# Block exponents and scales of the weights made per group of two or four chunks instead of per chunk

## What was changed

Exponents and scales are made by one instruction each for a group of chunks: 0 and 1, 2 and 3, 4 to 7, and 8 to 11. The block maxima remain one instruction per chunk, and a table says in which unit (`8 * k + n`) each maximum, exponent and pair of scales is made. Before, chunk c had its maximum in unit 12 + 4c (with 8 units more for c of 8 and above), and the exponent and the scales in the two units behind it. GpSimd's first multiply now waits for the scales of the chunk's group.

```diff
+        W_GROUPS = ((0, 2), (2, 4), (4, 8), (8, WCH))
+
+        def groups_by(c):
+
+            return sum(c0 <= c for c0, _ in W_GROUPS)
...
             def weight_scaled(c):
-                gp.wait_ge(wam_done, c + 1)
+                gp.wait_ge(wam_done, groups_by(c))
...
-            def weight_scales(c, n):
-                if n == 0:
-                    if c % 4 == 0:
-                        ve.wait_ge(ld_wf[c // 4], 16)
-                    block_max("wa", w_am[:, c, :, :], wf[:, c, :])
-                elif n == 1:
-                    block_exponent("wa", w_am[:, c, :, :])
-                elif n == 2:
-                    block_scales("wa", w_am[:, c, :, :], done=wam_done)
+            def weight_max(c):
+                if c % 4 == 0:
+                    ve.wait_ge(ld_wf[c // 4], 16)
+                block_max("wa", w_am[:, c, :, :], wf[:, c, :])
+
+            def group(c0, c1):
+                return w_am[:, c0:c1, :, :].rearrange("p c s n -> p s c n")
+
+            W_OPS = {12: ("max", 0), 13: ("max", 1), 14: ("exponent", 0), 15: ("scales", 0),
+                     20: ("max", 2), 21: ("max", 3), 22: ("exponent", 1), 23: ("scales", 1),
+                     24: ("max", 4), 26: ("max", 5), 28: ("max", 6), 29: ("max", 7),
+                     30: ("exponent", 2), 31: ("scales", 2),
+                     40: ("max", 8), 44: ("max", 9), 48: ("max", 10), 50: ("max", 11),
+                     52: ("exponent", 3), 53: ("scales", 3)}
+
+            def weight_scales(u):
+
+                op, i = W_OPS.get(u, (None, 0))
+                if op == "max":
+                    weight_max(i)
+                elif op == "exponent":
+                    block_exponent("wa", group(*W_GROUPS[i]))
+                elif op == "scales":
+                    block_scales("wa", group(*W_GROUPS[i]), done=wam_done)
...
                     hs = 2 * k + n // 4
-                    if chunk(hs, 3) is not None:
-                        weight_scales(chunk(hs, 3), n % 4)
+                    weight_scales(UNITS * k + n)
```

## The program it belongs to

```
x = x + xattn(layernorm(x), ctx, mask, mask, Wq, bq, Wk, bk, Wv, bv)    # 8 batches, 16 heads, 128 x 256
x = x + ffn(layernorm(x), w_gate, w_up, w_down)                        # 256 -> 1024 -> 256

def _quantize_mx(x, ebits, mfrac, emax_elem, max_norm):                 # blocks of 32 along the last axis
    xb = x.reshape(shp[:-1] + (shp[-1] // 32, 32))
    amax = jnp.max(jnp.abs(xb), axis=-1, keepdims=True)
    sexp = jnp.floor(jnp.log2(jnp.where(amax == 0, 1.0, amax))) - emax_elem
    scale = jnp.exp2(jnp.clip(sexp, -127.0, 127.0))
    return (_quantize_elem(xb / scale, ebits, mfrac, max_norm) * scale).reshape(shp)

gate = q_act(x) @ q_w(w_gate).T ; up = q_act(x) @ q_w(w_up).T
out = q_act(silu(gate) * up) @ q_w(w_down).T
```

## Baseline

| | |
|---|---|
| time, median of 3 runs | 232.51 us (232.26 to 233.82) |
| the profiled execution, its own time | 232.58 us |
| its span | 230.7 us |
| VectorE (DVE) busy | 193.3 us, 84% |
| TensorE (PE) busy | 155.2 us, 67% |
| GpSimd (POOL) busy | 147.5 us, 64% |
| ScalarE (ACT) busy | 128.4 us, 56% |
| VectorE busy in 80 to 100, 100 to 120, 120 to 140, 140 to 160 us | 19.0, 19.1, 18.1, 18.2 us |
| batches 3, 4, 5, 6, from their first `max_group` to that of the next | 15.5, 15.2, 15.9, 13.9 us |

### Profiler output for the unedited kernel

How to read it: one execution, slowest core, us unless ns; L and a number is a source line. 1 busy time by engine, 2 the same in 40 slices (tenths; PEclk the granted TensorE clock), 3 DMA queues, 4 the chain that set the end, 5 groups by cost and what they waited for, 6 DMA issues and landing times.

```text
span 230.7 us, 4090 instructions
## 1 busy us (share of the span) xinstructions
PE 155.2 (67%) x1365; PEld 60.9 (26%) x1368; DVE 193.3 (84%) x346; ACT 128.4 (56%) x250; POOL 147.5 (64%) x183
## 2 busy tenths in 40 slices
PE   1734389872886787776768777683885657657384
PEld 0111144431222232221222322121121214334253
DVE  7576399898699998999899799979656999899950
ACT  3433110653586678785688797783785226445242
POOL 4146016866177579778867447899943678977870
PEclk9985555996599979999799999998599559999889
DMA  5679999931736811111101121011212100000002
GB/s 162 172 202 286 292 217 201 284 104 40 204 82 182 258 32 36 31 42 31 28 27 32 29 50 31 26 33 29 52 28 55 41 6 5 21 23 23 23 26 68
DMA packets 21876, 20.27 MB, mean 88 GB/s; under 512 B 4744, under 2 KB 20512, under 8 KB 21856
## 3 DMA queue, kind: packets, MB, share of 16 engines
q1 hardware_dynamic: 20224, 18.49, 31.3%
q0 software_dynamic: 624, 0.93, 1.4%
q10 hardware_dynamic: 1008, 0.60, 1.3%
HBM read 10.96 MB, written 2.56 MB: 59 GB/s over the span
## 4 chain that ended last, share of the span: by engine, by line
DVE 25%; PE 25%; issue 16%; POOL 11%; ACT 9%; DMA 7%; ACTq 1%; POOLq 1%; SPq 1%
DVE negmax L910 10%; PE o_bank L1258 7%; ACT probs L774 6%; PE s_bank L1231 5%; POOL qk_p L570 4%; PE r_bank L1208 4%; DMA sg<-sg 3%; PE o_bank L1179 2%; DVE xn L1024 2%; DMA fill_d<-wf 2%; DMA den_c<-att_d 2%; DVE probs L1033 2%; DVE w_am L949 1%; PE o_bank L1281 1%; DVE w_am L942 1%
## 5 line engine op out<-in xcount | busy, mean ns | idle before, releaser
L910 DVE TENSOR_REDUCE negmax<-r_bank 128x4 f32<-128x1024 f32 x64 | 77.3, 1212 | 8.3 <-PE r_bank L1208 8.3
L774 ACT ACTIVATE probs<-s_bank 128x512 f32<-128x512 f32 x112 | 60.6, 593 | 25.7 <-PE s_bank L1231 25.6
L1258 PE MATMUL o_bank<-probs,v_s 128*9 128x256 f32 x512 | 43.6, 415 | 8.0 <-ACT probs L774 6.2
L1231 PE MATMUL s_bank<-qs,ks 64*128 64x256 bf16 x224 | 23.7, 293 | 17.0 <-ACT probs L774 13.9
L1208 PE MATMUL r_bank<-ks,qs 64*128 64x256 bf16 x256 | 27.9, 301 | 5.6 <-DVE negmax L910 4.3
L1306 PE MATMUL r_bank<-qk_f,x_qt 128*128 128x512 bf16 x61 | 18.3, 437 | 13.4 <-DVE xn L1024 12.5
L501 POOL TENSOR_TENSOR qk_r<-wf,w_am 128x512 f32<-128x512 f32 x12 | 13.4, 1118 | 11.9 <-DVE w_am L957 11.9
L728 ACT ACTIVATE sg<-r_bank 128x512 f32<-128x512 f32 x16 | 9.6, 597 | 15.8 <-PE r_bank L1306 15.8
L507 POOL TENSOR_TENSOR qk_r<-qk_r 128x512 f32<-128x512 f32 x12 | 15.3, 1273 | 4.1 <-DVE qk_r L1017 4.1
L560 POOL TENSOR_TENSOR cs<-xn,probs 128x512 f32<-128x512 f32 (+1 forms) x8 | 13.3, 1668 | 6.6 <-DVE probs L957 6.6
L509 POOL TENSOR_TENSOR qk_r<-qk_r 128x512 f32<-128x512 f32 x12 | 15.4, 1286 | 0.9
(11 more groups left out here) (122 smaller groups left out, 324.3 us busy)
## 6 DMA issues: line engine op xcount, KB each, us to landing
ks<-qk_p SPq DMA_DIRECT2D x23, 128.0 KB, 2.8
qs<-qk_p SPq DMA_DIRECT2D x23, 128.0 KB, 2.5
att_d<-o_sb SPq DMA_DIRECT2D x32, 36.0 KB
xs<-in_x SPq DMA_DIRECT2D x4, 256.0 KB, 4.7
cs<-in_ctx SPq DMA_DIRECT2D x4, 256.0 KB, 4.5
wf<-in_L_ffn_w_gate SPq DMA_DIRECT2D x1, 1024.0 KB, 15.2
wf<-in_L_ffn_w_up SPq DMA_DIRECT2D x1, 1024.0 KB, 17.3
wf<-in_L_ffn_w_down SPq DMA_DIRECT2D x1, 1024.0 KB, 5.9
```

What stands on the lines that cost most here:

```text
L774: act.activation(probs[:, u % PR, :, :], s_room(b, n, e).rearrange("p (i t) -> p i t", t=T), ACT.Exp, scale=1.0 / SQRT_HD).then_inc(exp_do ...
L910: ve.tensor_reduce(negmax[:, b % 2, th, :, 2 * g:2 * g + 2], r_bank[m % 2][:, :, :].rearrange("p e (i s) -> p e i s", s=S), op=ALU.max, ax ...
L1231: last = pe.matmul(s_room(b, n, e)[:, T * i2:T * (i2 + 1)], ks[rows, 2 * h4 + i2, cols_of(b, 128, 128 * sh)], qs[rows, 2 * h4 + i2, cols_o ...
L1258: last = pe.matmul(o_bank[g // 2][32 * j:32 * j + HD + 1, T * (g % 2):T * (g % 2 + 1)], v_s[:, TH * b + sh, H2 * e + 2 * g + i2, :], probs ...
```

## A guess before measuring

VectorE was taken as the busiest engine in the attention batches: 1.9 + about 1 - 0.3 = 2.6 us saved, 0.4 of it (1.0 us) reaching the end, plus a little near 150 us, giving 231.2 us, range 228.8 to 233.3.

## Measured

New time over old: 1.0091, so slower.

| | before | after |
|---|---|---|
| time, median of all executions timed in turn | 233.74 us (12) | 235.31 us (12) |
| ratio of the times, 95% interval | | 1.0091 [1.0057, 1.0125] |
| the profiled execution: its own time, its span | 232.58, 230.7 us | 235.7, 233.9 us |
| VectorE busy | 193.3 us, 84% | 192.4 us, 82% |

The change made the kernel slower by 0.9%. A second comparison on another occasion gave 1.0078 [1.0016, 1.0140]. The ratios leave out disturbed executions, those more than 1.5% above the shortest of the same kernel, and the medians in this table take all of them, so the two need not agree in the third digit.

What follows compares the result with a forecast made beforehand.

Steps and rivals of the forecast that it cites:

- 24 small VectorE instructions are worth 2.6 us of VectorE time: Attention batches: 24 x 0.08 = 1.9 us, plus about 1 us of vanished waits, less 0.3 us for wider instructions.
- 0.4 of that reaches the end: Attention batches: about 0.4 of VectorE's saved work shortens the end, judged from batch 6; 0.4 x 2.6 is 1.0 us.
- the moved block maxima are about even between the batches: Moving maxima makes batch 3 heavier and batches 4 and 7 lighter; the effect was put at about even.
- the loads come in time: The loads of the weights land long before the earlier block maxima need them; no time was charged.
- the other 0.3 us, expected behind it: Crowded stretch near 150 us: a little more saving, as the last chunk's maximum and scales vanish there.
- a gain ahead of this wait is lost: Each batch waits for denominators coming back by DMA; a gain before that wait is lost; no separate size given.
- most of the exponent's 0.5 us was a wait on a GpSimd instruction which the next clamp would inherit: Without the exponent, the clamp meets the same GpSimd multiply; most of the wait moves and is not saved.
- the adverse way: GpSimd's first multiply moves under VectorE's mask and magic-number instructions: 0.4 us in eight chunks, 235 us; slower by over 1%: 0.10.

## Review

### Why the prediction was wrong

Forecast were 231.2 us and a small gain, 0.6% of the 232.5 us of the kernel before, on a chain of four steps: 24 small VectorE instructions are worth 2.6 us of VectorE time; 0.4 of that reaches the end; the moved block maxima are about even between the batches; the loads come in time. Measured was a loss of 0.9%, 235.3 us against 233.7 us for the kernel before in the same comparison. So 1.2 of the 4.1 us between forecast and measurement is the kernel before, which took longer there than in its first three runs.

**The main cause.** The loss has two parts, and only one of them belongs to the instructions that were changed. The larger part comes before them: in two pairs of traces the changed kernel was 2.8 and 2.2 us late when unit 12 began, behind which the first changed instruction runs, of 3.2 and 2.8 us between the spans. TensorE waited there for a small transfer, which landed 2.4 and 1.9 us later than in the kernel before; why it did is open (below). The smaller part is the change's own. The stretch from unit 12 to unit 63, which holds all of the changed instructions but those of the last chunk, took 98.0 us in both traces of the changed kernel against 97.6 and 97.4 us before. That is 0.5 us more, where the forecast had 1.0 us less; the other 0.3 us, expected behind it, did not show either, since the rest took 84.7 or 86.2 us in both kernels.

**The step that failed** is "moving maxima makes batch 3 heavier and batches 4 and 7 lighter: about even", together with GpSimd's earlier multiply, which the sum put at nothing and named only as a rival. In the mean of two traces each, batches 3 and 6, which got more maxima, grew by 1.1 and 0.4 us (15.0 to 16.1, 13.9 to 14.4 us). Of batches 4 and 7, which lost two each, 7 fell by 0.7 us (13.8 to 13.1 us, from unit 56 to 63) and 4 grew by 0.3 us (15.4 to 15.7 us). That is 1.1 us lost over these four batches, savings included; batches 2 and 5 gave back 0.7 us, and 0.1 us went ahead of batch 2.

Two things are behind batch 4. Its lighter load met the early multiply: one mask instruction there started 0.08 us behind a multiply of GpSimd and took 1.27 in place of 0.42 us. With GpSimd's first multiply held back to its old unit, and all else of the change kept, batch 4 took 14.9 us and the stretch 97.2 us, 0.8 us less than in the changed kernel. And the batch also waits for denominators that come back by DMA: 0.3 and 1.3 us in the two traces of the kernel before, 1.0 and 1.8 us in the changed one, 1.6 us with the multiply held. The prediction itself said that a gain ahead of this wait is lost; it did not apply this to the maxima that it took out of batch 4. That this wait is what keeps the rest of the gain back is argued from these lengths and was not tested.

So of a forecast gain of 1.3 us 0.3 us came in with the multiply held, and the early multiply turned it into a loss of 0.5 us. Whether the missing 1.0 us is the maxima that were not even, or less than 0.4 of the saved work reaching the end, no run separates.

**What the maxima alone cost.** With the maxima moved and the exponents and scales still made per chunk, the stretch took 100.9 us, 3.4 us more than before. This is not the price of the maxima in the changed kernel. In units 21 and 29 the maximum stood behind an exponent that was itself held up by GpSimd, and pushed the clamp behind GpSimd's next multiply: 1.05 us lost in each, 2.1 us of the 3.4. In the changed kernel the same maxima stand where the exponents had been held up, and both units take 2.05 us, as before the change. What is left is 1.3 us for the maxima and 0.8 us that grouping gives back, the price of the early multiply included. The other order, grouped exponents with the maxima in their old units, was not run. Nor is a maximum worth the same everywhere. By the distance of starts it is 0.6 us, but those added in units 13 and 44 cost 0.0 and 0.2 us here, and the one in unit 26 cost 1.1 us, since the mask behind it was held up as well. What was taken out of batches 4 and 7 brought 0 to 0.1 us.

**The waits that moved.** The prediction held that most of the exponent's 0.5 us was a wait on a GpSimd instruction which the next clamp would inherit. That was right: exponents and scales fell by 8.1 us of busy time, the clamp rose by 3.0 us and the mask by 1.5 us. The forecast of the adverse way had the right mechanism: GpSimd's first multiply, freed from waiting for each chunk's scales (its idle time before them fell from 11.9 to 5.5 us), slides over VectorE's mask. But it expected 0.4 us in each of eight chunks, 3.2 us in all, and by the hold the early multiply costs 0.8 us. Only in one chunk did the hold take a long mask away; in another the mask stayed long with it (0.95 us), because of the maximum ahead of it. That 235.3 us was measured, next to the adverse forecast of 235 us, is luck and does not confirm its price.

The Trainium skill, page "SBUF — State Buffer", section "SBUF: two separate sides", says that VectorE in a two-port mode and GpSimd hold a shared port pair as an exclusive lock for a whole instruction, and that the other blocks. The traces agree: the mask took 0.42 us when it started ahead of GpSimd's multiply and 1.27 us when it started 0.08 us behind one of 1.07 us. In which mode the mask ran no trace shows.

**The part before the change.** In two pairs of traces the changed kernel was already 2.8 and 2.2 us late when unit 12 began, where nothing of the change has run: a transfer of 0.8 KB of bias rows took 7.7 and 7.0 us against 6.2 and 5.1 us, and TensorE waited for it. It was not the time of issue: in the second pair both were issued at 21.66 us, and they landed at 26.8 and 28.7 us. With the maxima moved alone and with the multiply held it took 5.3 and 5.5 us, so this is not a property of the grouping as such. Moved about 10 us earlier in both kernels it delays nobody, and unit 12 begins at 45.4 to 46.5 us in both. The kernels are then 0.2% and 0.9% apart in two comparisons, where they were 0.9% and 0.8% apart with the late transfer, and neither of the gaps with the early transfer is clear of the noise. So what came up ahead of the change is most of the 3.2 us between the first two spans; how much of the measured 0.9% it is, the runs do not settle. Why it landed later in both traces of the changed kernel is open; there are only two traces of each.

**What stays open.** In the traces with equal starts the stretch was 1.9 us longer, not 0.5, and 1.5 us of that goes with a lower granted clock (0.57 to 0.66) at the end of batch 6. Both traces are of longer executions of that kernel (232.5 and 233.2 us, its shortest took 228.9 us), so it may not be there in the others. That the lower clock falls there because of the change is not shown; the kernel before had a stretch at 0.50 as well, in batch 5 of one trace. With the multiply held in the same setting the stretch took 97.1 us and the clock was 1.00 there.

### What to carry to other kernels

Where one engine is the busiest in every batch, ask for each batch separately what else sets its length, before moving work between batches: here batches that got more work grew by 1.5 us, and of two that got less one fell by 0.7 us and the other did not fall at all. Ask also what a moved instruction stands next to. In a place where the engine is held up anyway it costs nothing; where it pushes the next instruction behind one of another engine it costs more than its own length, 1.05 against 0.6 us here. For the same reason an experiment with half of a change need not measure that half: look whether it has clashes of its own. Price a small instruction by the distance of starts, not by its duration: durations hold waits that the next instruction inherits. When a wait on another engine is loosened as a side effect, check what that engine will now run into, and put the old wait back as an experiment; here it cost three lines and turned the stretch from 0.5 us worse to 0.3 us better. And compare the traces at the place where the first changed instruction runs: here most of the difference was there already.

### What the runs showed of the hardware that was not expected

A small instruction's cost by starts agreed with the Trainium skill, page "Perfetto Trace Analysis", section "Optimizing Scalar/DVE Operations", which gives about 60 ns of overhead for VectorE on SBUF, about half of the profiled latency: here the starts lie 0.08 us apart and the durations are 0.16 us. The same section says that grouping can help if the engine is saturated; here 24 instructions less made the stretch 0.3 us shorter, and only with GpSimd's multiply held back.

Not every VectorE instruction was held up by GpSimd. The block maxima, reductions of 128 x 512, took 0.66 to 0.68 us each, also the one that ran while GpSimd was in a multiply of 1.27 us; a 128 x 16 exponent in the same place took 0.67 us, where its shortest took 0.14 us.

A transfer of 0.8 KB issued by GpSimd took 5.1 to 7.7 us while transfers of 128 KB each were being issued from another queue, and 2.7 to 4.0 us when issued about 10 us earlier. Its place in time was worth 1.5% and 1.2% of the kernel before in two comparisons (0.9846 and 0.9876 of the time), more than the change under study.
